# A Mamba stage in which chunks overlap and half of the next batch's x projection and convolution moves into this one

**Profile.** How to read it: one execution, slowest core, us unless ns; L and a number is a source line. 1 busy time by engine, 2 the same in 40 slices (tenths; PEclk the granted TensorE clock), 3 DMA queues, 4 the chain that set the end, 5 groups by cost and what they waited for, 6 DMA issues and landing times.

```text
span 3348.7 us, 130371 instructions
## 1 busy us (share of the span) xinstructions
PE 2908.6 (87%) x49200; PEld 2610.3 (78%) x49200; DVE 2037.2 (61%) x10414; ACT 1130.9 (34%) x5347; POOL 305.9 (9%) x1164
## 2 busy tenths in 40 slices
PE   6777669999999999999999999999999974857757
PEld 4444469999999998999999999999999962525435
DVE  5555546574756647475674846557484656776756
ACT  2222124352534425253342524335252422212111
POOL 2000001110111111011110101111010100000000
PEclk9787767859587685967768586776958675978879
DMA  2000330000000000000000000000000020000000
GB/s 90 0 0 0 99 110 4 3 6 3 5 4 3 5 2 6 3 4 4 3 5 2 5 3 4 4 3 5 3 5 3 4 80 1 1 6 6 0 6 6
DMA packets 26085, 42.24 MB, mean 13 GB/s; under 512 B 7887, under 2 KB 18375, under 8 KB 25159
## 3 DMA queue, kind: packets, MB, share of 16 engines
q1 hardware_dynamic: 25415, 33.46, 3.0%
HBM read 31.36 MB, written 2.10 MB: 10 GB/s over the span
## 4 chain that ended last, share of the span: by engine, by line
PE 80%; DVE 12%; issue 4%; ACT 2%; DVEq 0%; DMA 0%; POOL 0%; SPq 0%; ACTq 0%; POOLq 0%
PE ps L613 32%; PE ps L672 20%; PE ps L684 9%; PE ps L784 3%; PE ps L583 3%; PE ps L760 2%; PE ps L546 1%; PE ps L477 1%; PE ps L566 1%; PE ps L777 1%; DVE arena L1436 1%; PE ps L742 1%; PE ps L645 1%; DVE arena L1420 1%; PE ps L748 1%
## 5 line engine op out<-in xcount | busy, mean ns | idle before, releaser
L613 PE MATMUL ps<-hfA,wA 128*128 128x4 bf16 (+2 forms) x18432 | 589.0, 170 | 73.6 <-DVE hfA L1121 38.2
L613 PE MATMUL ps<-hfB,wB 128*128 128x4 bf16 (+2 forms) x18432 | 596.4, 170 | 56.4 <-DVE hfB L1182 33.3
L613 PEld LDWEIGHTS ps<-hfA,wA 128*128 128x128 bf16 x18432 | 539.8, 104 | 107.8 <-DVE hfA L1121 33.3
L613 PEld LDWEIGHTS ps<-hfB,wB 128*128 128x128 bf16 x18432 | 548.1, 104 | 79.8 <-DVE hfB L1182 27.5
L1242 DVE TENSOR_TENSOR sgM<-sgM,ps 128x256 f32<-128x256 f32 x352 | 148.4, 422 | 594.5 <-ACT sgM L873 594.5
L672 PE MATMUL ps<-hA,arena 128*128 128x128 f32 x3392 | 472.2, 290 | 0.0
L672 PEld LDWEIGHTS ps<-hA,arena 128*128 128x128 f32 x3392 | 442.2, 206 | 0.0
L873 ACT ACTIVATE sgM<-ps 128x256 f32<-128x256 f32 x352 | 135.3, 384 | 797.9 <-PE ps L672 797.9
L684 PE MATMUL ps<-hE,arena 128*128 128x128 f32 x2816 | 372.1, 275 | 0.0
L684 PEld LDWEIGHTS ps<-hE,arena 128*128 128x128 f32 x2816 | 342.7, 192 | 0.0
L1080 DVE TENSOR_REDUCE smB<-ps 128x8 f32<-128x32 f32 x1536 | 289.5, 188 | 51.7 <-PE ps L613 32.8
(11 more groups left out here) (250 smaller groups left out, 3845.6 us busy)
## 6 DMA issues: line engine op xcount, KB each, us to landing
arena<-in_rg SPq DMA_DIRECT2D x7, 640.0 KB, 7.6
arena<-in_ru SPq DMA_DIRECT2D x7, 640.0 KB, 8.0
arena<-in_rd SPq DMA_DIRECT2D x7, 640.0 KB, 8.4
arena<-in_xT SPq DMA_DIRECT2D x2, 1024.0 KB, 6.5
outT<-arena SPq DMA_DIRECT2D x8, 256.0 KB, 2.7
arena<-in_fWinT SPq DMA_DIRECT2D x1, 2040.0 KB, 9.4
arena<-in_fWoutT SPq DMA_DIRECT2D x1, 1920.0 KB, 13.1
arena<-in_WinT SPq DMA_DIRECT2D x1, 1160.0 KB, 9.4
```

The source lines that it names most:

```text
L613: last = mm_(y[:, m - lo, q, 0:parts], w3[:, part, k, cols[m] * P:(cols[m] + 1) * P], h3[:, 0:parts, k], start=part == 2 and m == lo and k ...
```

**Starting point.**

- time, median of 3 runs: 3356.12 us (3352.33 to 3356.49)
- the profiled execution's own time: 3350.41 us
- its span: 3348.7 us
- mean granted TensorE clock: 0.756 of full speed
- PE, DVE, ACT busy over the span: 87%, 61%, 34%
- the four Mamba batches: from 19.6 to about 393 us

**Computes.**

```python
proj = jnp.einsum('btd,pd->btp', x, W_in)     # z 512 | x 512 | B 64 | C 64 | dt 8
z, x_conv = proj[..., :512], proj[..., 512:1024]
xc = silu(causal_conv(x_conv, conv_w))        # 4 taps on each channel
dt = jnp.clip(jax.nn.softplus(dt_raw + dt_bias), 0.0001, 0.5)
# in chunks: cum = cumsum(A * dt), decay = exp(cum_i - cum_j) below the diagonal
y_intra = einsum(C @ B.T * decay, xc * dt)    # inside a chunk
state = chunk_decay * state + delta           # from chunk to chunk
y_inter = exp(cum) * (C @ state)
y = (y_intra + y_inter) * rsqrt(mean(y * y) + eps) * silu(z)
return jnp.einsum('bti,di->btd', y, W_out)
```

**Modification.**

- `Gd`, `xdt` and `xw` have two copies, and two PSUM banks take the products in turn. VectorE prepares chunks 0 and 1 before it takes the result of chunk 0, and then chunk c+2 after the result of c.
- softplus (ScalarE's Exp and Ln, and the VectorE steps to `la`) stands ahead of the sigmoids and products for z; z's projection is split over the places between.
- The x projection and convolution are split into two halves of two tiles. Half 0 of the next batch is projected after the last chunk's products, and its taps and SiLU stand before the addition that closes this batch; the next input is scaled after the result of chunk 0. Before the loop, half 0 of the first batch is done by itself; in the last batch the extra half is worked on data that nothing reads.
- The decays' rows go through three PSUM banks in half chunks.

```diff
+XM = ((2, 3), (0, 1))
+ROWB, YBANK = (2, 3, 0), (5, 1)
 OFF_X, OFF_B, OFF_C, OFF_DT = DI, 2 * DI, 2 * DI + NS, 2 * DI + 2 * NS
...
-        Gd = v["Gd"].rearrange("p (h i) -> p h i", h=NH)
-        xdt, xw, ya = (v[n].rearrange("p (h e) -> p h e", h=NH) for n in ("xdt", "xw", "ya"))
+        Gd = v["Gd"].rearrange("p (a h i) -> p a h i", a=2, h=NH)
+        xdt, xw = (v[n].rearrange("p (a h e) -> p a h e", a=2, h=NH) for n in ("xdt", "xw"))
+        ya = v["ya"].rearrange("p (h e) -> p h e", h=NH)
...
-            with pe.Fori(1, B + 1) as it:
-
-                pe.wait_ge(v_x1, KD * it)
-                pe.wait_ge(v_u, KD * it + KD)
-                for m in range(KI):
+
+            def x_proj(g, u_ready):
+
+                pe.wait_ge(v_u, u_ready)
+                for m in XM[g]:
                     for k in range(KD):
                         last = mm_(ps[:, m], win[:, k, OFF_X + m * P:OFF_X + (m + 1) * P], uT[:, k],
                                    start=k == 0, stop=k == KD - 1)
                     last.then_inc(p_xc, 1)
+
+            x_proj(0, 2 * KD)
+            with pe.Fori(1, B + 1) as it:
+
+                pe.wait_ge(v_x1, KD * it)
+                x_proj(1, KD * it + KD)
...
+                def z_proj(i):
+
+                    m = XM[i // 2][i % 2]
+                    pe.wait_ge(v_cv, KI * TAPS * it + 2 * TAPS * (i // 2) + 2 * (TAPS - 1) + i % 2 + 1)
+                    for k in range(KD):
+                        last = mm_(ps[:, m], win[:, k, m * P:(m + 1) * P], uT[:, k], start=k == 0, stop=k == KD - 1)
+                    last.then_inc(p_z, 1)
+
+                def rows(c):
+
+                    for g in range(2):
+                        q = 2 * c + g
+                        if q < 3:
+                            pe.wait_ge(v_z, KI * it + q + 1)
+                        else:
+                            pe.wait_ge(v_L, NH * UN * it + NH // 2 * (q - 2))
+                        for h in range(NH // 2):
+                            last = mm_(ps[:, ROWB[q % 3], h * P:(h + 1) * P],
+                                       la[:, c, NH // 2 * g + h:NH // 2 * g + h + 1].to_broadcast([P, P]), tri,
+                                       start=True, stop=True)
+                    last.then_inc(p_cb, 1)
+
+                def turn_x(c):
+
+                    if c == 0:
+                        pe.wait_ge(v_xc, KI * it + KI)
+                        pe.wait_ge(a_bc, 2 * it + 2)
+                    else:
+                        pe.wait_ge(v_xd, 2 * UN * it + 2 * c)
+                    for m in range(KI):
+                        last = nc.tensor.transpose(ps[:, 4, m * P:(m + 1) * P], xcT[:, m, c * P:(c + 1) * P], ident[:])
+                    last.then_inc(p_xt, 1)
+
+                z_proj(0)
+                z_proj(1)
+                pe.wait_ge(v_la, it + 1)
+                lav = la.rearrange("p c h -> p (c h)")
+                mm_(ps[:, 7, 288:288 + UN * NH], tri, lav, start=True, stop=True)
+                mm_(ps[:, 7, 320:320 + UN * NH], one, lav, start=True, stop=True).then_inc(p_cum, 1)
+                z_proj(2)
+                rows(0)
+                z_proj(3)
                 pe.wait_ge(a_bc, 2 * it + 2)
                 for c in range(UN):
                     s_ = slice(c * P, (c + 1) * P)
                     last = mm_(ps[:, 6, s_], BT[:, s_], CT[:, s_], start=True, stop=True)
                 last.then_inc(p_st, 1)
-
...
+                        last = mm_(ps[:, YBANK[c % 2], h * HP:(h + 1) * HP], Gd[:, c % 2, h], xdt[:, c % 2, h],
+                                   start=True, stop=True)
...
+                    if c < UN - 1:
+                        last = mm_(ps[0:NS, 7], Bt[:, c], xw[:, c % 2].rearrange("p h e -> p (h e)"), start=True, stop=True)
+                    if c > 0:
+                        if c > 1:
+                            pe.wait_ge(v_ya, (UN - 1) * it + c - 1)
...
-                    if c + 1 < UN:
-                        turn_x(c + 1)
+                    if c + 2 < UN:
+                        rows(c + 2)
+                        turn_x(c + 2)
+                pe.wait_ge(v_L, NH * UN * it + NH * UN)
+                x_proj(0, KD * it + 2 * KD)
...
+            def x_sigmoids(at, g):
+
+                for i, m in enumerate(XM[g]):
+                    act.wait_ge(v_cv, KI * TAPS * at + 2 * TAPS * g + 2 * (TAPS - 1) + i + 1)
+                    fn(sgx[:, m], cacc[:, m], ACT.Sigmoid).then_inc(a_sx, 1)
+
+            x_sigmoids(1, 0)
             with act.Fori(1, B + 1) as it:
-                act.wait_ge(p_bc, it + 1)
-                nc.scalar.copy(BT, ps[0:NS, 4]).then_inc(a_bc, 1)
...
+
+                def z_sigmoids(g):
+
+                    for i, m in enumerate(XM[g]):
+                        act.wait_ge(v_xc, KI * it + 2 * g + i + 1)
+                        act.wait_ge(p_z, KI * it + 2 * g + i + 1)
+                        fn(sgx[:, m], ps[:, m], ACT.Sigmoid).then_inc(a_sz, 1)
+
+                x_sigmoids(it, 1)
                 act.wait_ge(v_dt, 4 * it + 1)
                 nc.scalar.copy(Bt, bdt[:, :, 0:NS]).then_inc(a_bt, 1)
-                act.wait_ge(p_st, it + 1)
-                nc.scalar.copy(STf, ps[:, 6]).then_inc(a_st, 1)
...
                 fn(dt_l, dt_e, ACT.Ln, bias=1.0).then_inc(a_l, 1)
-
+                act.wait_ge(p_bc, it + 1)
+                nc.scalar.copy(BT, ps[0:NS, 4]).then_inc(a_bc, 1)
+                nc.scalar.mul(CT, ps[0:NS, 5], NS ** -0.5).then_inc(a_bc, 1)
+                z_sigmoids(0)
                 act.wait_ge(p_cum, it + 1)
                 nc.scalar.copy(cum, cumP).then_inc(a_cum, 1)
+                z_sigmoids(1)
+                act.wait_ge(p_st, it + 1)
+                nc.scalar.copy(STf, ps[:, 6]).then_inc(a_st, 1)
                 fn(ecd, totP, ACT.Exp).then_inc(a_cum, 1)
                 fn(ecum, cumP, ACT.Exp).then_inc(a_ex, 1)
                 act.wait_ge(v_dte, 2 * it + 1)
                 fn(dte, dte, ACT.Exp).then_inc(a_ex, 1)
-                for c in range(UN):
+
+                def decay(c):
+
                     act.wait_ge(v_L, NH * UN * it + NH * (c + 1))
                     fn(Lb[:, c % 2], Lb[:, c % 2], ACT.Exp).then_inc(a_E, 1)
-                    if c >= 1:
-                        act.wait_ge(v_y, UN * it + c)
-                        fn(sqf, y4[:, c - 1], ACT.Square, accum_out=ss[:, 0, c - 1:c]).then_inc(a_ss, 1)
-                        act.wait_ge(a_ss, UN * it + c)
-                act.wait_ge(v_y, UN * it + UN)
-                fn(sqf, y4[:, UN - 1], ACT.Square, accum_out=ss[:, 0, UN - 1:UN]).then_inc(a_ss, 1)
+
+                decay(0)
+                decay(1)
+                for c in range(UN):
+                    act.wait_ge(v_y, UN * it + c + 1)
+                    fn(sqf, y4[:, c], ACT.Square, accum_out=ss[:, 0, c:c + 1]).then_inc(a_ss, 1)
...
                 fn(ss[:, 2], ss[:, 1], ACT.Sqrt).then_inc(a_rs, 1)
+                x_sigmoids(it + 1, 0)
...
+
+            def scaled(to, x_, gate, b):
+
                 for k in range(KD):
-                    ts(uT[:, k], xT[:, k, bass.ds(it - 1, 1)].rearrange("p b t -> p (b t)"),
-                       gate1[:, k, bass.ds(it - 1, 1)], None, ALU.mult).then_inc(v_u, 1)
+                    ts(to[:, k], x_[:, k, b].rearrange("p b t -> p (b t)"), gate[:, k, b], None, ALU.mult).then_inc(v_u, 1)
+
+            def taps(at, g):
 
                 for j in range(TAPS):
-                    for m in range(KI):
+                    for i, m in enumerate(XM[g]):
                         w = conv[:, m, TAPS - 1 - j:TAPS - j]
                         if j == 0:
-                            dve.wait_ge(p_xc, KI * it + m + 1)
+                            dve.wait_ge(p_xc, KI * at + 2 * g + i + 1)
                             ts(cacc[:, m], ps[:, m], w, None, ALU.mult).then_inc(v_cv, 1)
                         else:
-                            dve.wait_ge(v_cv, KI * TAPS * it + KI * (j - 1) + m + 1)
+                            dve.wait_ge(v_cv, KI * TAPS * at + 2 * TAPS * g + 2 * (j - 1) + i + 1)
                             stt(cacc[:, m, j:], ps[:, m, 0:T - j], w, cacc[:, m, j:], ALU.mult, ALU.add).then_inc(v_cv, 1)
 
+            def silu_x(at, g):
+
+                for i, m in enumerate(XM[g]):
+                    dve.wait_ge(a_sx, KI * at + 2 * g + i + 1)
+                    tt(xcT[:, m], cacc[:, m], sgx[:, m], ALU.mult).then_inc(v_xc, 1)
+
+            scaled(uT, xT, gate1, slice(0, 1))
+            taps(1, 0)
+            silu_x(1, 0)
+            with dve.Fori(1, B + 1) as it:
+                taps(it, 1)
                 dve.wait_ge(p_bdt, it + 1)
                 tt(dt_r, bdt[:, :, NS:], dtb.unsqueeze(1).to_broadcast([P, UN, NH]), ALU.add).then_inc(v_dt, 1)
                 dve.wait_ge(v_dt, 4 * it + 1)
                 stt(dt_ab, dt_r, -1.0, dt_r, ALU.mult, ALU.min).then_inc(v_dt, 1)
-                for m in range(KI):
-                    dve.wait_ge(a_sx, KI * it + m + 1)
```

(125 more changed lines are left out.)

19 lines of the change are left out of this document (6 added, 13 removed).

**After the run.** New time over old: 0.9747, so faster.

The changed kernel takes 3268.79 us (median of 4 runs, 3265.93 to 3273.71) against 3354.22 us (4 runs, 3351.23 to 3356.49) for the kernel before: a ratio of 0.9747, 95% interval 0.973 to 0.9764. The span of the profiled execution went from 3348.7 to 3267.2 us, 81.5 us less. The Mamba stage, up to the first copy of the recurrences' state, ends at 317.9 us in place of 393.0: 75.1 of the 81.5 us.

What follows compares the result with a forecast made beforehand. The prediction took the Mamba stage's hand-overs between VectorE and TensorE as the bound. Terms of 22 us a batch, taken as 20, gave 80 us over four batches, less about 12 for the first: 68 us, so 3288 us, range 3262 to 3316.

Steps and rivals of the forecast that it cites:

- What bounds the stage: Mamba stage: neither engine is full; the hand-overs bound it, with VectorE standing still 3.71 to 7.31 us at each.
- Half of the projection and convolution moved: Start of a batch to the end of its taps: 18.3 us, of which about 9.5 should stay, 9 us saved.
- Softplus ahead of z: Mamba batch: takes softplus's table loads and three small VectorE steps out of the chain, about 3 us.
- Chunks, 10 us: Two copies let chunk c+1 be prepared before c's result is taken: about 10 of 42 us a batch saved.
- The step that failed: Mamba batch: 20 us taken in place of 22, as nearly always busy TensorE will itself be waited for more.
- The three terms: Per Mamba batch: moved half 9 us, softplus about 3 us, idle time between chunks about 10 us; 22 us together.
- The first batch, 12 us ahead of the loop: First Mamba batch: has no batch ahead to hide its half under and pays about 12 us for it.
- The way to a slower kernel: Recurrences: granted clock falls from 0.74 to 0.71, about 104 us more, kernel ends at 3392 us; chance of slower 0.03.

**Why the prediction was right, and where it was off.**

The change shortens the Mamba stage because VectorE stands far less at its hand-overs to TensorE: in batches 2 to 4 its busy time went from 151.5 to 149.6 us and its idle time from 126.3 to 61.6 us, which is 64.7 of the 66.6 us by which these batches got shorter. Of the 22.2 us a batch about 18 are the hand-overs themselves and about 4 a higher TensorE clock, which came with the shorter stops. The prediction named the hand-overs and not the clock. Its 3288 us against 3268.8 measured has the right direction; the gain of 68 us was 17 too small. Of these, 7 us lie in the stage, 6.4 behind it where nothing was changed, and 3.9 are the difference between the profiled runs and the medians.

The stretches below are the mean of batches 2 to 4. A comparison at like clocks is between the kernel before and the changed kernel, each with matmuls that nothing reads put into TensorE's waits: their granted clocks were 0.94 and 0.95 to 0.97.

- **What bounds the stage.** The prediction said that neither engine is full and that the waits between them set the time. The trace after bears it out: same work, fewer waits. With VectorE's old order of chunks put back alone, the stage took 46.0 us more; with the moved half put back, 19.3; with softplus put back, 9.6. That these sum to 74.9 us, where the stage got 75.1 us shorter, is partly chance: with the old order put back the chunks took 45.8 us a batch, 3.2 more than in the kernel before, and a single copy of the buffers cost 7.4 us of the stage besides.
- **Half of the projection and convolution moved, 9 us a batch forecast.** From the addition that closes a batch to the end of the next one's taps it was 19.5 us and is 10.4: 9.1 us, and 8.0 at like clocks. Putting the half back alone cost 5.9 us a batch: 7.4 in this stretch, of which the chunks gave 2.0 back, as they no longer held the scaling of the next input. The 1.7 us between 9.1 and 7.4 may go with the taps in two halves, the first of which starts under the projection; that was not tested.
- **Softplus ahead of z, 3 us.** From the end of the taps to the first decays it was 16.7 us and is 13.0: 3.7 us, and 2.5 at like clocks. Put back alone, with z's projection in one piece again, it cost 5.0 us. The trace has ScalarE's two table loads for softplus at 1.28 us each, before as after; only their place changed. By the Trainium skill, page "ScalarE activation tables: per-element evaluation and per-set limits", section "What a function is on this engine", a change of set costs one load of 1283 ns; the trace agrees with its 1.28 us.
- **Chunks, 10 us.** From the first decays to the scaling of y it was 42.6 us and is 34.4, which now holds the 0.87 us of the next input's scaling: 8.2 us, and 8.3 at like clocks. Put back alone the old order cost 11.1 us a batch, more than this. The prediction tied the gain to the two copies; with one copy and the new order a batch took only 1.1 us more. It is the order, in which a result is asked for after the next work was handed on, that fills the waits. The second bank for the products and the three banks for the decays' rows were never put back, so their share is not shown.
- **The step that failed.** The prediction took 2 us off the 22 us a batch, "as TensorE, busy nearly throughout, will itself be waited for more". TensorE was busy nearly throughout, 63.3 of 70.4 us a batch, but it was waited for less: VectorE's waits for the x projection, the products of chunks 1 to 3 and the output projection fell from 80.6 to 20.0 us over three batches. With shorter stops it was granted a clock of 0.88 to 0.90 in place of 0.80 to 0.82, and the same matmuls took 63.3 us a batch in place of 68.2. The clock was taken as given, and it depends on the waits that the change removes. How much is it worth? The kernel before, with the extra matmuls, came to a clock of 0.94 and to 85.5 us a batch from 92.6: 7.1 us. The changed kernel treated in the same way came to 0.95 and more and to 67.5 us from 70.4. So 18.0 of the 22.2 us are the hand-overs at like clocks, and about 4 us are the clock. In the trace after, sixteen matmuls of a chunk take 3.65 us at a granted clock of 0.50 and 1.90 us in the next chunk at 1.00: two levels, a factor of 1.92 apart. By the Trainium skill, page "TensorE: Matmul & The Clock Gate", section "What's actually happening", the array has two clocks, 1.2 and 2.4 GHz; the trace agrees.
- **A sum that is partly luck.** The three terms sum to 22 us a batch and the batch got 22.2 us shorter. But at like clocks they came to 8.0, 2.5 and 8.3 us, less 0.8 lost at the end of the batch: 18.0 in all. Each term was taken 0.5 to 1.7 us too large, and the clock, which the prediction left out, made up for it.
- **The first batch, 12 us ahead of the loop.** It took 84.5 us (20.38 to 104.84) against 70.4 for the others: 14.1 us. Against 93.8 us before, it gained 9.3 us, about the 8 forecast.
- **The way to a slower kernel.** A lower clock in the recurrences did not come: from the first to the last expert stage they took 2173.4 us at 0.74 before and 2172.6 us at 0.74 after. The rest behind the stage was 6.4 us shorter; it differs by more than that among kernels that leave it untouched, so nothing is put down to the change there. The profiled spans differ by 81.5 us and the medians by 85.4, where the four runs of either kernel lie 5 to 8 us apart.

**What to carry to other kernels.**

Where two engines pass work back and forth, look at the order in which one of them hands on work and asks for results: let it prepare and hand on the next piece before it asks for a result; a second buffer may add little once the order is right (here 1.1 us a batch, where the old order cost 11.1). A chain of waits can have a second price: here TensorE's matmuls ran at a clock of 0.80 to 0.82 between long stops and at 0.88 to 0.90 between shorter ones. So when waits go away, the busy time of TensorE may get shorter too. And when a time is compared over a long kernel, measure the changed stage by itself: here the stages that nobody touched differed by up to 43.5 us between kernels.

**What the runs showed of the hardware.**

Stages that no edit touched changed their time when the instructions ahead of them were changed. In the loop of recurrences and experts, TensorE's groups of the changed kernel (window 394.60 to 2567.20), idle time last:

```profile
L639 PE MATMUL ps<-hfB,wB 128*128 128x4 bf16 (+2 forms) x17280 | 564.4, 170 | 26.8 <-issue 23.5 <-DVE ps L1236 0.2
L639 PE MATMUL ps<-hfA,wA 128*128 128x4 bf16 (+2 forms) x17280 | 553.7, 170 | 29.8 <-issue 26.4
```

and with extra matmuls in the Mamba stage (381.80 to 2580.00):

```profile
L648 PE MATMUL ps<-hfB,wB 128*128 128x4 bf16 (+2 forms) x17280 | 563.4, 170 | 4.5 <-issue 0.3 <-DVE ps L1245 0.2
L648 PE MATMUL ps<-hfA,wA 128*128 128x4 bf16 (+2 forms) x17280 | 555.5, 170 | 75.1 <-issue 68.9 <-DVE hfA L1205 2.7
```

The matmuls are as many and as long; idle time in which TensorE waited for nothing that the profile shows went from 49.9 to 69.2 us, and the loop from 2172.6 to 2198.2. In the kernel before that idle time was 46.6 us, and with its extra matmuls 31.8, the loop 2173.4 and 2155.5 us. So the shift goes both ways. Nor does it take added instructions: with the moved half put back the loop took 2183.3 us. That it comes from where the loop's code lies in TensorE's program is a guess that was not tested.

The clock fell after short stops in one place and not in another. In the changed kernel chunk 0's matmuls ran at the lower level (3.65 us) after stops of 1.66 and 0.56 us, and at the higher one, 1.97 us, in the kernel whose extra matmuls cut the first stop to 0.32 us. In the kernel before, three rows of the second batch are:

```profile
155.04 1.99 PE L546 MATMUL ps<-arena 128*128 128x64 f32 x16 [2.46 <-DVE arena L1034]
...
172.07 1.99 PE L546 MATMUL ps<-arena 128*128 128x64 f32 x16 [2.94 <-DVE arena L1034]
...
183.36 3.67 PE L546 MATMUL ps<-arena 128*128 128x64 f32 x16 [4.37 <-DVE arena L1034]
```

The same sixteen matmuls kept the higher level after stops of 2.46 and 2.94 us and had the lower one after 4.37 us. So the length of the last stop alone does not settle it; what does is not shown here.
